# Bank addresses of a group as 16-bit numbers, read by one eight-register load

### What does this kernel compute?

```python
def _gin_agg(h, src, dst, eps, n_nodes):
    agg = jax.ops.segment_sum(h[src], dst, num_segments=n_nodes)
    return (1.0 + eps) * h + agg

# _L0_gnn_ref
h = _gin_agg(x, src, dst, eps1, n)
h = relu(h @ W1a + b1a); h = relu(h @ W1b + b1b)
h = _gin_agg(h, src, dst, eps2, n)
h = relu(h @ W2a + b2a); out = h @ W2b + b2b

# reference
x = x + _L0_gnn_ref(_layernorm(x), edge_index, ...)
x = x + _L0_ffn_ref(_layernorm(x)[None], ...)[0]     # top-2 of 8 experts
```

### What does the change do?

The table of bank addresses and the turn, eight numbers for each group, becomes 16-bit, 16 bytes for each group. TensorE reads it with one load of eight registers where two loads of four stood. VectorE computes the numbers in a 32-bit table as before (`table_w`) and converts them: one more instruction, on one partition.

```diff
-        table = at(o, "table", [P, IGROUPS, IG + 1], I32)
+        table = at(o, "table", [P, IGROUPS, IG + 1], I16)
+        assert (IG + 1) * 2 == 16
...
+        table_w = at(RING + IPAD * 4 + ATILES * 4, "table_w", [P, IGROUPS, IG + 1], I32)
...
             for g in range(IGROUPS):
                 h = g % TB
-                for k in range(0, IG + 1, 4):
-                    pe.load(reg[k:k + 4], table[0:1, g, k:k + 4])
+                pe.load(reg, table[0:1, g, :])
                 pe.reg_alu(turn, reg[IG], 1, ALU.max)
...
-            v.tensor_scalar(table[one, :, 0:IG], row_i[one, 0:ITEMS_PAD].rearrange("p (g k) -> p g k", k=IG), NB - 1, 9,
+            v.tensor_scalar(table_w[one, :, 0:IG], row_i[one, 0:ITEMS_PAD].rearrange("p (g k) -> p g k", k=IG), NB - 1, 9,
                             ALU.bitwise_and, ALU.logical_shift_left)
             last_t = row_i[one, 0:ITEMS_PAD].rearrange("p (g k) -> p g k", k=IG)[:, :, IG - 1:IG]
-            then(v.tensor_scalar(table[one, :, IG:IG + 1], last_t, 1, None, ALU.arith_shift_right))
-            v.tensor_scalar(table[one, :, IG:IG + 1], table[one, :, IG:IG + 1], 1, None, ALU.add).then_inc(tables_made, 1)
+            then(v.tensor_scalar(table_w[one, :, IG:IG + 1], last_t, 1, None, ALU.arith_shift_right))
+            v.tensor_copy(table[one, :, 0:IG], table_w[one, :, 0:IG])
+            v.tensor_scalar(table[one, :, IG:IG + 1], table_w[one, :, IG:IG + 1], 1, None, ALU.add).then_inc(tables_made, 1)
```

More of the change, by code:

```diff
@@ L9 @@
 I32 = mybir.dt.int32
+I16 = mybir.dt.int16
 U8 = mybir.dt.uint8
```

### What does the profiler show before the change?

How to read it: one execution, slowest core, us unless ns; L and a number is a source line. 1 busy time by engine, 2 the same in 40 slices (tenths; PEclk the granted TensorE clock), 3 DMA queues, 4 the chain that set the end, 5 groups by cost and what they waited for, 6 DMA issues and landing times.

```text
span 1263.9 us, 17629 instructions
## 1 busy us (share of the span) xinstructions
PE 1105.2 (87%) x5370; PEld 822.9 (65%) x5371; DVE 440.7 (35%) x1130; ACT 343.5 (27%) x644; POOL 160.8 (13%) x152
## 2 busy tenths in 40 slices
PE   4666666299999999999999999999999718999996
PEld 1333333275656566565777888888888707999995
DVE  6999999810101010100104131313131343333331
ACT  2888887501111111111100000100000003434342
POOL 1000000000000000000013020110202032434343
PEclk9999998699999999999999999999999958999998
DMA  8355444772324233422783344444432292444442
GB/s 222 137 206 209 200 200 198 278 249 83 125 83 156 84 134 117 142 89 72 254 303 127 113 146 151 134 139 151 146 121 67 70 329 53 71 71 69 67 71 28
DMA packets 83065, 179.07 MB, mean 142 GB/s; under 512 B 13282, under 2 KB 52139, under 8 KB 82885
## 3 DMA queue, kind: packets, MB, share of 16 engines
q1 hardware_dynamic: 70422, 159.73, 36.4%
q0 software_dynamic: 12144, 18.61, 7.2%
q10 hardware_dynamic: 447, 0.00, 0.0%
HBM read 114.37 MB, written 64.61 MB: 142 GB/s over the span
## 4 chain that ended last, share of the span: by engine, by line
PE 71%; DVE 9%; DMA 9%; issue 5%; SPq 3%; ACT 2%; DVEq 0%; POOL 0%; POOLq 0%; ACTq 0%
PE psum L699 35%; PE psum L728 7%; PE psum L718 7%; DMA out_dram<-yb,dest_i 7%; DVE pick_m L958 5%; PE psum L836 4%; PE psum L847 4%; PE psum L765 3%; PE psum L710 3%; PE psum L681 3%; DVE pick_s L958 2%; PE psum L702 2%; SPq L401 1%; DMA ring<-a_d 1%; DVE diag_f L1009 1%
## 5 line engine op out<-in xcount | busy, mean ns | idle before, releaser
L699 PE MATMUL psum<-ring,gp 128*128 128x512 f32 (+1 forms) x1400 | 324.0, 382 | 2.1 <-DVE diag_lo L1012 1.5
L699 PEld LDWEIGHTS psum<-ring,gp 128*128 128x128 f32 x1400 | 247.1, 188 | 49.1 <-issue 2.4
L699 PE MATMUL psum<-ring,xp 128*128 128x512 f32 (+1 forms) x700 | 174.8, 398 | 22.2 <-DVE diag_lo L1012 22.2
L681 PE MATMUL psum<-pick_m,pick_s 128*128 128x400 f16 x616 | 129.7, 357 | 69.2 <-DVE pick_m L958 28.4
L699 PEld LDWEIGHTS psum<-ring,xp 128*128 128x128 f32 x700 | 125.9, 190 | 56.0 <-issue 33.1
L681 PEld LDWEIGHTS psum<-pick_m,pick_s 128*128 128x128 f16 x616 | 62.9, 102 | 135.7 <-issue 112.2
L958 DVE TENSOR_TENSOR pick_m<-key,col_h 128x2800 f16<-128x2800 f16 x88 | 141.6, 1609 | 0.0
L836 PEld LDWEIGHTS psum<-xbT,w_now 128*128 128x128 f32 x864 | 106.9, 195 | 4.9 <-ACT xbT L618 2.2
L836 PE MATMUL psum<-xbT,w_now 128*128 128x128 f32 x864 | 107.6, 279 | 1.4 <-DVE w_now L1180 0.9
L489 POOL DMA_INDIRECT out_dram<-yb,dest_i x54 | 84.5, 1564 | 143.0 <-DMA out_dram<-yb,dest_i 103.5
L847 PE MATMUL psum<-we,hbT 128*128 x432 | 102.0, 379 | 0.0
(11 more groups left out here) (176 smaller groups left out, 843.1 us busy)
## 6 DMA issues: line engine op xcount, KB each, us to landing
ring<-a_d SPq DMA_DIRECT2D x60, 1280.0 KB, 5.7
a_d<-strip SPq DMA_DIRECT2D x60, 640.0 KB, 3.0
we<-in_L_ffn_W_dram SPq DMA_DIRECT2D x2, 4096.0 KB, 23.2
xb<-rows_d SPq DMA_DIRECT2D x54, 128.5 KB, 2.0
g_d<-g_st POOLq DMA_DIRECT2D x11, 512.0 KB, 2.9
ring<-a_d SPq DMA_DIRECT2D x10, 320.0 KB, 3.3
xp_f<-in_x_dram SPq DMA_DIRECT2D x1, 3072.0 KB
xs<-in_x_dram SPq DMA_DIRECT2D x1, 3072.0 KB
```

The costliest lines, as they stand in the source:

```text
L681: pe.matmul(psum[:, ds(off, MC)], pick_s[h][:, k, :], pick_m[h][:, k, :], start=False, stop=False, skip_group_check=True).then_inc(items_d ...
L699: mm = pe.matmul(to[:, 0:w], of, moving, start=(s == 0 and k == 0), stop=last and not mine)
```

### How long did it take before?

| | before |
|---|---|
| median of 3 runs | 1264.9 us |
| the profiled execution | 1265.56 us |
| its span in the trace | 1263.9 us |
| mean granted TensorE clock | 0.961 |
| TensorE busy (matmul) | 1105.2 us, 87% |
| TensorE weight load | 822.9 us, 65% |
| VectorE busy | 440.7 us, 35% |
| ScalarE busy | 343.5 us, 27% |
| group matmuls (L681) | from 28.0 us to 222.8 us (start of the last) |

### What happened to the run time?

The kernel now needs 8.9% more time.

| | before | after |
|---|---|---|
| median | 1264.8 us (4 runs) | 1378.4 us (4 runs, 1374.5 to 1379.5) |
| ratio to before | | 1.0893, 95% interval 1.087 to 1.0917 |
| span of the profiled execution | 1263.9 us | 1377.6 us |
| last group matmul begins | 222.8 us | 336.9 us |
| mean granted TensorE clock | 0.961 | 0.881 |

The change made the kernel 113.7 us slower, and all of it arises in the stage of the 88 groups: 336.9 - 222.8 = 114.1 us. From about 30 us behind that stage to the end, both kernels take the same (252 to 1263.9 us is 1011.9 us, 366 to 1377.6 us is 1011.6 us, with a granted clock of 0.97 in both).

The account below looks back on a forecast made before the run. The prediction took VectorE to set the group stage's pace; of 29 us saved on TensorE's sequencer at most 8 us would count, half taken as 4 to 5 us, giving 1260.3 us, range 1256.0 to 1265.3.

Parts of the forecast that it names:

- The prediction's sum: 88-group stage: one load less cuts TensorE's group to about 1.6 us, 29 us in all, of which 4 to 5 us counts.
- the rival that the prediction named: Group stage: eight 16-bit registers cost two loads or more, say 0.75 us, plus lower-clock groups; about 1268 us, slower chance 0.07.
- the 2.06 us between VectorE's starts: Group stage: `pick_s` and `pick_m` together start anew about every 2.06 us, 181 us for 88 groups, setting the pace.
- 1.90 us for TensorE's group: Group stage: TensorE unhindered starts groups 1.90 us apart, 1.35 us matmul and 0.55 us gap, with two 332 ns loads.
- the 9.0 us of VectorE's waiting: Group stage: VectorE was held up by TensorE for only 9.0 us, taken as a cap on the gain.
- the 24 gaps of TensorE that ended with nothing but issue: Group stage: only these, 19.6 us in all, gain from a shorter load, at most 24 x 0.33 = 8 us; half taken.
- The conversion on VectorE was absorbed, as forecast: VectorE's new conversion, about 0.47 us, lies ahead of a 1.89 us wait for the column sums and costs nothing.

### Why was the prediction wrong?

The prediction was 1260.3 us, 4 to 5 us faster; the change made the kernel 113.7 us slower.

**The main cause: a register filled from a 16-bit element is slow.** The prediction's sum held only if a load of 16 bytes into eight registers still cost about 0.33 us, as a load of 16 bytes into four registers did. The load took 1916 ns at least. Two runs settle which part of the change that is. With the 16-bit table read by two loads of four registers, each load took at least 980 ns and the kernel 1382.6 us: all of the loss, without an eight-register load. With the 32-bit table read by one load of eight, the load took at least 587 ns and the kernel 1252.8 us: none of the loss, and a gain of 12 us. From the minima, four more registers cost 1916 - 980 = 936 ns, 234 ns each, from 16-bit elements and 587 - 325 = 262 ns, 65 ns each, from 32-bit elements. In these four kinds of load the time goes by the number of elements and their width, and halving the bytes made it 3.6 times as long for each register. This was the step that failed: no row before showed a load of 16-bit elements, so its price was a guess from one shape, and the rival that the prediction named, eight registers from 16-bit elements at the cost of two loads or more, was priced with 0.75 us for the load where at least 1.9 us came.

**How it reaches the end of the kernel.** TensorE's queue runs load, turn, waits and seven matmul issues in order, and the next load starts only about 0.77 us after a group's first matmul. With the 16-bit table read by one load, the first matmul began 397 ns after the end of the load in 87 of the 88 groups, so TensorE waited for nothing but the load. In all, the loads of the 88 groups took 206.3 us where they had taken 83.1 us, which is 123.2 us more; 10.5 us came back, 5.1 us because no second load follows the first and 5.4 us between groups (2.0 us of it is a shorter first wait for VectorE). That is 112.7 us, and 113.7 us were measured. That time in the queue is enough as an explanation, and not something else that 16-bit elements do, is shown by the run with two more 32-bit loads of four in each group: its queue took 90.1 us more than that of the kernel before (58.6 us of loads, 31.3 us of gaps and register operations) and it took 86.7 us longer than the kernel before on the same chip, while VectorE waited 89.4 us for TensorE.

**VectorE did not set the pace before; TensorE's queue did.** The prediction set the 2.06 us between VectorE's starts against 1.90 us for TensorE's group, and read the 9.0 us of VectorE's waiting as the most that was to be had. The 1.90 us belonged to a group whose loads were both short. The load's row had minimum, median and maximum of 325, 332 and 1195 ns; its mean, added up over the trace, is 83.1/176 = 0.472 us, since 64 of the 176 took over 340 ns. With them the stage took 201.3/88 = 2.29 us for a group, or 2.21 us without the 6.7 us that the first group waited for VectorE's first tables, more than VectorE's 2.06 us. From the 21st group on, TensorE's first matmul began 3.0 to 6.1 us after its `pick_m` was finished.

The prediction also held that a shorter load counts only in the 24 gaps of TensorE that ended with nothing but issue, 19.6 us in all. TensorE's waits in the kernel before, from 28 to 223 us (us in total, times, longest):

```profile
PE psum L681 <- DVE pick_m L958: 28.4, 32, 1.4
PE psum L681 <- ACT psum L535: 21.0, 20, 3.7
PE psum L681 <- issue: 19.6, 24, 1.5
```

That was too few. In 54 of the 88 groups the first matmul began within 25 ns of the shortest distance, 396 ns, after the end of the group's last load, so nothing but the load had held it up. Only 17 of the 24 gaps put down to issue stand before these groups, but so do 24 of the 32 put down to VectorE (22.5 of the 28.4 us) and 12 of the 20 put down to ScalarE (10.8 of 21.0 us). So the kernel that read the 32-bit table by one load of eight gained 12 us, and the one that made only one load of four (with the wrong banks for four items) 15 us, where 4 to 5 us had been forecast for a saving of this kind. VectorE had lost 11.8 us against starts 2.06 us apart: the 9.0 us that a view lists as waiting are a part of it. In both runs it lost 0.2 us. That is also where the gain ends: 88 x 2.06 = 181 us is VectorE's own floor, and both runs reached it. With one 32-bit load of eight TensorE's last group still began at 210.0 us, 2.9 us after VectorE's last table was done; with one load of four it began at 206.5 us, 0.3 us after.

**The lower clock is a companion and not a cause.** The prediction's rival gave part of the loss to more groups at the lower clock. The granted clock from 28 to 210 us did fall from 0.95 to 0.62, and the matmuls of the stage were busy for 199.8 us after 129.7 us, which looks like 70 us. But the next load starts a median 0.77 us after a group's first matmul in groups at the lower clock (541 ns for a matmul) and 0.77 us in those at the higher one (333 ns); the load then covers the rest of the matmuls. The queue's time between groups was even 5.4 us shorter than before. With two loads of four from 16-bit elements every matmul of the stage took 510 ns or more, as at the lower clock, and the queue's time between groups was again no longer than before, 110.2 us. (That run's trace has no record of the clock before 366.9 us. The granted clock of 1.00 that a view prints for its stage, and with it the 0.98 of the whole run, is therefore no measurement.)

**The conversion on VectorE was absorbed, as forecast.** It stands ahead of a wait for TensorE's column sums, and VectorE's first `pick_m` started at 25.9 us after 26.1 us.

### What carries over to other kernels?

Count a register load by its elements and their width, and measure the new width once before packing a table: here 32-bit elements cost 65 ns for each further register and 16-bit ones 234 ns, so the eight-register load was a gain of 12 us by itself and the packing turned the change into a loss of 114 us. For an instruction in an engine's queue whose longest is several times its median, add up its whole time in the stage; the loads that looked like 0.33 us were 0.47 us on the mean, and that decided which engine was the bound. Where a view names another engine as the releaser of a wait, compare the end of the register load as well: here the first matmul followed it by 0.4 us in most groups, whatever engine was named. A load that is repeated to see what it costs stays in the program only if its value is used: the kernel with the two loads written three times still had 176.

### What did the runs show of the hardware?

- A register load on TensorE's queue took, at least, 325 ns (four, 32-bit), 587 ns (eight, 32-bit), 980 ns (four, 16-bit) and 1916 ns (eight, 16-bit). The Trainium skill, "DMA: Bandwidth & Descriptors", section "Latency and other measured facts", gives a `tensor_load` a floor of about 600 ns. The traces of this case differ, since four 32-bit elements were in registers after 325 to 332 ns in most loads.
- The long loads come in company with transfers: in the kernel before, the first 330 ns of a load that took over 340 ns overlapped with 45 DMA packets on average, and with 12 for the others; with one 32-bit load of eight (over 600 ns, and the others) it was 45 and 2. That is a coincidence in the traces, and no run took the transfers away.
- TensorE's queue goes on to the next group's load 0.77 us after the group's first matmul (0.79 us in the kernel before), when the seven take 1.35 us at the higher clock and 2.51 us at the lower one. With a 16-bit load of eight, 1.92 us or more, the matmuls that are left are over before the load is.
- The first matmul of a group, at an address from a register, began at the earliest 396 ns after the end of the load that fills its registers, in the kernel before as in the changed one.
